# Cross-attention kernel: a rebuilt first 50 microseconds, with 18 products of zeros at TensorE's start

## The chip, the cores and the metric

One core of one Trainium2 chip. The metric is the device time of one execution in microseconds (us). The kernel before takes 872.8 us, the median of three runs (872.53 to 872.92).

## What is computed

Inputs: x of 16 x 56 x 128, a context of 16 x 1500 x 128, a mask of 16 x 56 x 1500 (all true here). Everything is float32.

```python
n  = layernorm(x)
q, k, v = (einsum('...i,hio->...ho', a, W) for a, W in ((n, Wq), (ctx, Wk), (ctx, Wv)))   # 16 heads of 64
p  = softmax(q @ k.T / sqrt(56) + (0 if mask else -inf))       # 56 x 1500 for each head and batch
x  = x + concat(p @ v) @ Wo
h  = layernorm(x)
x  = x + ffn_layer(h)    # rmsnorm, causal self-attention (16 heads of 8), then 8 experts of 448, two chosen per row
```

## The kernel before, in words

**Folding.** Queries and keys are never projected apart. `fold_weights(0, g)` multiplies Wq and Wk of four heads into `a_w` (four groups of heads, taken in `FOLD_ORDER` = 3, 0, 1, 2, one bank of PSUM each); `fold_weights(1, g)` does the same with Wv and Wo into `b_w`. Groups 0 and 1 lie on the lower 64 partitions of the weight tiles, groups 2 and 3 on the upper 64; groups 3 and 0 need the first half of the load (semaphore `s_wqk`), groups 1 and 2 the second (`s_wqk2`). `fold_queries(pair, k)` multiplies the normalised rows `xnT` of two batches by four heads of `a_w`. ScalarE takes the result as a high part (`q_hi`, `take_queries`), VectorE the remainder (`q_lo`, `split_queries`). Context keys (`kT_hi`, `kT_lo`) and values (`v_hi`, `v_lo`) are split in the same way, and each product is three matmuls: high x high, low x high, high x low.

**Tiles and chunks.** A batch has 896 rows (16 heads x 56), which are 7 tiles of 128, and 1500 context positions, which are 3 chunks of 500: 21 chunks of scores per batch. `score(b, d)` makes chunk d (three matmuls of 128 x 500) into one of two PSUM banks. VectorE's `mask_scores` adds the mask's bias, writes it to `p_rows` and keeps the row minimum; after three chunks of a tile `join_minima` closes it. ScalarE's `exponentials` does 128 x 1500 with its sum, VectorE's `invert` one reciprocal, GpSimd's `normalise` the scaling. GpSimd also makes the bias rows (`mask_bias`) and `v_lo`.

**Steps.** `step(b)` runs 24 units u for each batch on every engine: TensorE turns (`turn`) a block of 125 positions of the 4 (units 0 to 11) or 3 (units 12 to 23) tiles, makes one chunk of scores of batch b + 1, and adds the values' product of the unit two before (`weigh`). ScalarE and VectorE split each turned block into `p_hi` and `p_lo` (`high_part`, `low_part`). Unit 0 waits for four normalised tiles of batch b (`s_p`), unit 12 for all seven. In batches 1 and later, tiles 4 to 6 are exponentiated, inverted and normalised inside the batch's own step (`EXP_OWN`, `INVERT_OWN`, `NORMALISE_OWN`), and chunks are taken over four tiles at a time. In batch 0 they go tile by tile, and all seven tiles are done ahead of step 0.

**The head** is what stands ahead of step 0: the DMAs on the SyncE queue in the order x, weights (four parts), identity, keys 0, three masks, values 0, two masks, the weights for `b_w`, keys 1, more masks; VectorE's layernorm of x (`xn`); TensorE's four weight folds, eight transposes of `xn`, three query folds, then 21 chunks of scores of batch 0 with the fourth query fold after chunk 5 (`QUERIES_AT`) and the four folds of `b_w` after chunks 9, 12, 15 and 18 (`WEIGHTS_FOLD_AT`). Every engine takes its own instructions strictly as written, so an instruction that waits holds all that stand behind it. `s_xn` counts normalised pairs, `s_xT_used` copies of `xnT`, `s_masked` masked chunks: `score` n waits until n - 1 chunks are masked.

Of the kernel before, what the change touches and what calls it, by code (L numbers as in the profile page):

```python
# [14 lines left out]
B, SQ, D = 16, 56, 128  # L15
SK = 1500
H, DH = 16, 64
# [17 lines left out]
LOW = 32  # L35
NA, LAG_E = 5, 4
# [72 lines left out]
QUERIES_AT, QUERIES_SPLIT_AT = {5: 3}, {1: 2, 5: 3}  # L109
# [24 lines left out]
def xattn_ffn_kernel(nc: bass.Bass, t, out):  # L134

    ctx, cross, folding = ExitStack(), ExitStack(), ExitStack()
    with ctx:
# [223 lines left out]
        def _(sp):  # L361
            sp.wait_ge(s_set, 1)
            for half in range(2):
                sp.dma_start(x_rows[ROW2 * half:ROW2 * half + SQ, :, :],
                             t["x"].rearrange("(t two) q d -> two q t d", two=2)[half]).then_inc(s_x, 16)
            for part, loaded in enumerate((s_wqk, s_wqk2)):
                sp.dma_start(w_q[:, part], t["wqT"][:, part]).then_inc(loaded, 16)
                sp.dma_start(w_k[:, part], t["wkT"][:, part]).then_inc(loaded, 16)
# [72 lines left out]
        def _(pe):  # L441

            def fold_weights(which, g):

                part, rows = g in (1, 2), slice(DH * (g >= 2), DH * (g >= 2) + DH)
                w1, w2 = (w_vo[:, 0], w_vo[:, 1]) if which else (w_q, w_k)
                if which:
                    pe.wait_ge(s_wvo, 32)
                    pe.wait_ge(s_q_lo, 4)
                    if g >= 2:  # L450
                        pe.wait_ge(s_folded, len(banks) + g - 1)
                else:
                    pe.wait_ge((s_wqk, s_wqk2)[part], 32)
                o = misc[g % 2] if which else banks[g]
                for k in range(HEADS_FOLD):
                    mm = nc.tensor.matmul(o[:, k * D:(k + 1) * D], w1[rows, part, k, :], w2[rows, part, k, :],
                                          start=True, stop=True)
                mm.then_inc(s_fold, 1)

# [330 lines left out]
            for g in FOLD_ORDER:  # L790
                fold_weights(0, g)

            pe.wait_ge(s_const, 16)
            for i in range(PAIRS):
                pe.wait_ge(s_xn, i + 1)
                mm = nc.tensor.transpose(pT[i // 4][:, (i % 4) * D:(i % 4) * D + D], xn[:, i, :], ident[:])
                if i % 4 == 3:
                    mm.then_inc(s_xT, 1)

            pe.wait_ge(s_folded, len(banks))  # L800
            pe.wait_ge(s_xT_used, 2)
# [1060 lines left out]
```

## Time and profile before

| | before |
|---|---|
| median of three runs | 872.8 us (872.53 to 872.92) |
| the profiled execution's own time | 872.8 us |
| its span, first to last instruction | 870.7 us |
| TensorE busy | 845.4 us, 97% of the span |
| VectorE, ScalarE, GpSimd busy | 618.0, 562.5, 580.1 us |
| first slice of 21.8 us: TensorE, VectorE, ScalarE, GpSimd busy | 4, 5, 3, 2 tenths |
| second and third slice: TensorE busy | 9, 8 tenths |

How to read it: the time of an execution is the span and 2.1 us around it. A slice is a fortieth of the span. An engine's busy share is an average, and idle time of an engine that others do not wait for costs nothing. PE is TensorE's matmul side, PEld its weight loads, DVE VectorE, ACT ScalarE, POOL GpSimd, SP SyncE. A float32 matmul of the folds is two instructions in the trace, one of the scores or a transpose is one.

### The profile page before, as it was taken

To read this page: it belongs to the slowest core of one execution; us is meant where nothing else is said; L and a number is where in the kernel's file an instruction comes from. 1 tells how busy PE (TensorE), PEld (TensorE's weight loads), DVE (VectorE), ACT (ScalarE), POOL (GpSimd) and SP (SyncE) were. 2 spreads that over 40 slices of the span, in tenths; PEclk is the share of its full clock that TensorE was granted. 3 is DMA by queue.
4 is the path that set the end of the run, shared out by engine and by line. 5 is a ranking of instruction groups with operands and counts; after the bars stand their busy time and mean duration, and the time that the engine had idled before them with its cause. 6 is when DMAs were issued, how large, how long until landed. Compare 5 with 4: busy or idle time off the path is not lost. (4 is left out here: it accounts for less than half of the span.)

```text
span 870.7 us, 15516 instructions
## 1 busy us (share of the span) xinstructions
PE 845.4 (97%) x5324; PEld 740.4 (85%) x5324; DVE 618.0 (71%) x1722; ACT 562.5 (65%) x1095; POOL 580.1 (67%) x517
## 2 busy tenths in 40 slices
PE   4989999999999999999999999999999999999997
PEld 4679898988898889889988989898989977978796
DVE  5677776768776867786777777777777767677654
ACT  3547675767576757675666667666766676765653
POOL 2756676875687568757775777577757675556554
PEclk9999999999999999999999999999999999999999
DMA  7250213131312131213121211121121040300000
GB/s 242 74 153 28 98 37 107 27 107 28 107 28 95 33 113 28 84 42 107 37 74 52 95 48 65 61 84 51 63 64 47 34 153 2 127 1 1 1 12 11
DMA packets 26769, 57.02 MB, mean 65 GB/s; under 512 B 3460, under 2 KB 20724, under 8 KB 26692
## 3 DMA queue, kind: packets, MB, share of 16 engines
q1 hardware_dynamic: 26692, 56.05, 19.9%
q8 instruction: 42, 0.69, 0.3%
q14 instruction: 35, 0.29, 0.1%
HBM read 55.58 MB, written 0.46 MB: 64 GB/s over the span
## 5 line engine op out<-in xcount | busy, mean ns | idle before, releaser
L1214 DVE TENSOR_TENSOR p_lo<-pT,p_hi 125x512 fp32r<-125x512 f32 (+1 forms) x384 | 239.1, 623 | 163.2 <-ACT p_hi L884 161.2
L884 ACT CAST p_hi<-pT 125x512 fp32r<-125x512 f32 (+1 forms) x384 | 203.8, 534 | 211.0 <-PE pT L498 208.3
L1640 POOL TENSOR_SCALAR p_rows<-p_rows,inv 128x1500 f32<-128x1500 f32 x112 | 171.4, 1531 | 149.7 <-DVE inv L1209 148.3
L1195 DVE CUSTOM_DVE_ANT_0 p_rows<-scores,bias_rows 128x500 f32<-128x500 f32 x336 | 224.7, 669 | 7.2 <-PE scores L487 7.0
L498 PEld LDWEIGHTS pT<-ident,p_rows 128*125 128x125 f32 x1344 | 195.9, 187 | 24.4 <-DVE p_lo L1214 9.9
L498 PE MATMUL pT<-ident,p_rows 128*125 128x128 f32 x1344 | 212.5, 274 | 2.5 <-DVE p_lo L1214 2.5
L1633 POOL TENSOR_SCALAR bias_rows<-raw_mask 128x1500 bf16<-128x1500 uint8 x112 | 161.4, 1441 | 29.0 <-DVE xn L1156 11.7
L875 ACT ACTIVATE p_rows<-p_rows,min_all 128x1500 f32<-128x1500 f32 x112 | 174.0, 1554 | 9.6 <-DVE min_all L1204 9.5
L485 PE MATMUL scores<-kT_hi,q_hi 128*128 128x500 f32 x336 | 158.4, 471 | 3.7 <-DVE min_part L1195 1.5
L513 PE MATMUL outT<-p_hi,v_hi 125*128 125x512 f32 (+1 forms) x384 | 147.2, 383 | 0.3 <-DVE p_lo L1214 0.3
L515 PE MATMUL outT<-p_hi,v_lo 125*128 125x512 f32 (+1 forms) x384 | 140.4, 366 | 0.0
L514 PE MATMUL outT<-p_lo,v_hi 125*128 125x512 f32 (+1 forms) x384 | 140.3, 365 | 0.0
L486 PE MATMUL scores<-kT_hi,q_lo 128*128 128x500 f32 x336 | 130.6, 389 | 0.0
L487 PE MATMUL scores<-kT_lo,q_hi 128*128 128x500 f32 x336 | 130.4, 388 | 0.0
L1762 POOL TENSOR_TENSOR act_lo<-act_f,act_hi 128x448 fp32r<-128x448 f32 x56 | 65.8, 1180 | 55.9 <-ACT act_hi L1058 55.9
L514 PEld LDWEIGHTS outT<-p_lo,v_hi 125*128 125x128 f32 x384 | 73.1, 190 | 12.1
L513 PEld LDWEIGHTS outT<-p_hi,v_hi 125*128 125x128 f32 x384 | 72.2, 188 | 12.9 <-DVE p_lo L1214 0.7
L515 PEld LDWEIGHTS outT<-p_hi,v_lo 125*128 125x128 f32 x384 | 72.1, 188 | 8.6
L487 PEld LDWEIGHTS scores<-kT_lo,q_hi 128*128 128x128 f32 x336 | 63.1, 188 | 12.9
L1625 POOL TENSOR_TENSOR kT_lo<-raw_kT,kT_hi 128x500 fp32r<-128x500 f32 x42 | 53.1, 1265 | 27.2 <-ACT kT_hi L852 26.0
L1619 POOL TENSOR_TENSOR v_lo<-raw_v,v_hi 125x384 fp32r<-125x384 f32 x64 | 65.2, 1021 | 7.4 <-ACT v_hi L860 5.6
L485 PEld LDWEIGHTS scores<-kT_hi,q_hi 128*128 128x128 f32 x336 | 63.5, 189 | 7.8 <-issue 2.8
(219 smaller groups left out, 1178.9 us busy)
## 6 DMA issues: line engine op xcount, KB each, us to landing
raw_mask<-in_mask SPq DMA_DIRECT2D x112, 187.5 KB, 2.4
raw_kT<-in_ctxT SPq DMA_DIRECT2D x16, 750.0 KB, 4.3
raw_v<-in_ctx SPq DMA_DIRECT2D x16, 750.0 KB
up_raw<-in_w_up SPq DMA_DIRECT2D x4, 896.0 KB, 5.4
down_raw<-in_w_down SPq DMA_DIRECT2D x4, 448.0 KB, 6.2
w_q<-in_wqT SPq DMA_DIRECT2D x2, 256.0 KB, 4.3
w_k<-in_wkT SPq DMA_DIRECT2D x2, 256.0 KB, 5.3
w_vo<-in_wvT SPq DMA_DIRECT2D x1, 512.0 KB, 5.1
```

The costliest lines, as they stand in the source:

```text
L485: nc.tensor.matmul(o, q_hi[q][:, i, :], kT_hi[:, ks], start=True, stop=False)
L487: nc.tensor.matmul(o, q_hi[q][:, i, :], kT_lo[:, ks], start=False, stop=True).then_inc(s_scores, 1)
L498: mm = nc.tensor.transpose(pT[n % 2][0:KT, i * TR:(i + 1) * TR], p_rows[slot][:, j * KT:(j + 1) * KT], ident[:])
L513: nc.tensor.matmul(o, v_hi[:, vs], p_hi[w][:, 0:cols], start=(j == 0), stop=False)
L514: nc.tensor.matmul(o, v_hi[:, vs], p_lo[w][:, 0:cols], start=False, stop=False)
L515: nc.tensor.matmul(o, v_lo[:, vs], p_hi[w][:, 0:cols], start=False, stop=(j == NT - 1)).then_inc(s_pv, 1)
L875: nc.scalar.activation(p[:], p[:], ACT.Exp, scale=-1.0, bias=min_all[:, n:n + 1], accum_out=den[:, n:n + 1]).then_inc(s_exp, 1)
L884: nc.scalar.copy(p_hi[n % NP][:, 0:cols], pT[n % 2][0:KT, 0:cols]).then_inc(s_p_hi, 1)
L1195: nc.vector.tensor_tensor_reduce(out=p_rows[n % SLOTS][:, c * CH:(c + 1) * CH], in0=scores[g % 2][0:TR, 0:CH], in1=bias_rows[mask % MASKS] ...
L1214: nc.vector.tensor_tensor(p_lo[n % NP][:, 0:cols], pT[n % 2][0:KT, 0:cols], p_hi[n % NP][:, 0:cols], ALU.subtract).then_inc(s_p_lo, 1)
L1633: nc.gpsimd.tensor_scalar(bias_rows[n % MASKS][:], raw_mask[n % RAW_MASKS][:], -BIG, BIG, ALU.mult, ALU.add) \
L1640: nc.gpsimd.tensor_scalar(p[:], p[:], inv[:, n:n + 1], 1.0, ALU.mult, ALU.mult).then_inc(s_p, 1)
```

## The change

Ten edits, all in the head or in step 0:

- SyncE issues the first quarter of the weights ahead of x, without the wait for the cleared `x_rows`.
- TensorE waits for GpSimd's two memsets, then makes 18 products of zeros (112 rows, 64 x 128) into a PSUM bank that nothing reads.
- The weight folds alternate between the two groups that lie on different halves of the partitions (`fold_two`).
- Pair 0 is transposed by itself, copied by VectorE between its third and fourth pair of `xn`, and two query folds follow at once; the other seven pairs are transposed after these and copied by ScalarE.
- Key chunks and query groups of batch 0 are split alternately on ScalarE and VectorE; the third key chunk is split ahead of the third query group.
- The fourth query fold moves from after chunk 5 to after chunk 1, the low parts of the third and fourth query group to after chunks 0 and 2 of `mask_scores`.
- On ScalarE the first piece of the values stands ahead of the fourth query group, the other three between exponentials; on GpSimd the four `v_lo` stand between mask biases and normalisations.
- Chunks 12 to 20 of batch 0 go over tiles 4 to 6, as in the later batches, and these tiles' exponentials, inversions and normalisations move into step 0.
- ScalarE takes the `b_w` folds after the fourth exponential; the first two key chunks of batch 1 are split between these.
- The third key chunk of batch 1 is split in step 0, its low part on GpSimd.

```diff
+WARM = 18
 def chunk(b, d):
-    if b == 0:
+    if b == 0 and d < FIRST:
         return d // NCH, d % NCH
...
-    return CHUNKS - NCH + c if b == 0 else FIRST + 3 * c + 2
+    return FIRST + 3 * c + 2
...
-QUERIES_AT, QUERIES_SPLIT_AT = {5: 3}, {1: 2, 5: 3}
+QUERIES_AT, QUERIES_SPLIT_AT = {1: 3}, {0: 2, 2: 3}
...
-            sp.wait_ge(s_set, 1)
-            for half in range(2):
-                sp.dma_start(x_rows[...], ...).then_inc(s_x, 16)
             for part, loaded in enumerate((s_wqk, s_wqk2)):
                 sp.dma_start(w_q[:, part], t["wqT"][:, part]).then_inc(loaded, 16)
+                if part == 0:
+                    sp.wait_ge(s_set, 1)
+                    for half in range(2):
+                        sp.dma_start(x_rows[...], ...).then_inc(s_x, 16)
                 sp.dma_start(w_k[:, part], t["wkT"][:, part]).then_inc(loaded, 16)
...
+            def fold_two(ga, gb):
+                part = ga in (1, 2)
+                pe.wait_ge((s_wqk, s_wqk2)[part], 32)
+                for k in range(HEADS_FOLD):
+                    for g in (ga, gb):
+                        rows = slice(DH * (g >= 2), DH * (g >= 2) + DH)
+                        mm = nc.tensor.matmul(banks[g][:, k * D:(k + 1) * D], w_q[rows, part, k, :], w_k[rows, part, k, :],
+                                              start=True, stop=True)
+                        if k == HEADS_FOLD - 1:
+                            mm.then_inc(s_fold, 1)
+            def turn_x(first, end):
+                for i in range(first, end):
+                    pe.wait_ge(s_xn, i + 1)
+                    mm = nc.tensor.transpose(pT[i // 4][...], xn[:, i, :], ident[:])
+                mm.then_inc(s_xT, 1)
...
-            for g in FOLD_ORDER:
-                fold_weights(0, g)
+            pe.wait_ge(s_clear, 2)
+            for _ in range(WARM):
+                nc.tensor.matmul(misc[1][0:2 * GROUP, 0:128], v_ones[:], v_heads[:, 0, 0:2, :], start=True, stop=True)
+            fold_two(*FOLD_ORDER[0:2])
+            fold_two(*FOLD_ORDER[2:4])
             pe.wait_ge(s_const, 16)
-            for i in range(PAIRS):
-                ...
+            turn_x(0, 1)
+            pe.wait_ge(s_xT_used, 1)
+            for k in range(2):
+                pe.wait_ge(s_folded, k + 1)
+                fold_queries(0, k)
+            turn_x(1, 4)
+            turn_x(4, PAIRS)
             pe.wait_ge(s_folded, len(banks))
-            pe.wait_ge(s_xT_used, 2)
-            for k in range(3):
-                fold_queries(0, k)
+            fold_queries(0, 2)
...
-                    if b and u in own:
+                    if u in own:
                         exponentials(b, 4 + own.index(u))
...
             for i in range(PAIRS):
                 nc.vector.tensor_scalar(xn[:, i, :], ...).then_inc(s_xn, 1)
-            for half in range(2):
-                dve.wait_ge(s_xT, half + 1)
-                nc.vector.tensor_copy(xnT[:, 4 * half:4 * half + 4, :], pT[half][:]).then_inc(s_xT_used, 1)
+                if i == 2:
+                    dve.wait_ge(s_xT, 1)
+                    nc.vector.tensor_copy(xnT[:, 0, :], pT[0][:, 0:D]).then_inc(s_xT_used, 1)
...
-            for k in range(2):
-                split_queries(0, k)
+            for c in range(2):
+                split_first_keys(0, c)
+                split_queries(0, c)
+            split_first_keys(0, 2)
...
-            for c in range(NCH):
+            for c in range(2):
                 split_first_keys(1, c)
-            invert(0, TILES - 1)
```

What stands ahead of step 0 on ScalarE before: the weights' folds (L843), all key chunks (L852), then query groups (L867) and value pieces (L860), then the exponentials (L875), with the `b_w` folds (L841) between them.

```order
L852 CAST kT_hi<-raw_kT 128x500 x3
L867 CAST q_hi<-misc 128x112
L867 CAST q_hi<-misc 128x2x7x8
L867 CAST q_hi<-misc 128x112
L867 CAST q_hi<-misc 128x2x7x8
L860 CAST v_hi<-raw_v 125x384
L867 CAST q_hi<-misc 128x2x112 x2
L860 CAST v_hi<-raw_v 125x384
L867 CAST q_hi<-misc 128x2x112 x2
L860 CAST v_hi<-raw_v 125x384 x2
L875 ACTIVATE p_rows,den<-p_rows,min_all 128x1500
L867 CAST q_hi<-misc 128x2x112 x2
```

The same place after the change (L871 keys, L886 queries, L1107 the copies of `xnT`, L879 values, L894 exponentials):

```order
L871 CAST kT_hi<-raw_kT 128x500
L886 CAST q_hi<-misc 128x2x112 x2
L871 CAST kT_hi<-raw_kT 128x500
L1107 COPY xnT<-pT 128x384
L1107 COPY xnT<-pT 128x512
L886 CAST q_hi<-misc 128x2x112 x2
L879 CAST v_hi<-raw_v 125x384
L886 CAST q_hi<-misc 128x2x112 x2
L894 ACTIVATE p_rows,den<-p_rows,min_all 128x1500
L879 CAST v_hi<-raw_v 125x384
L894 ACTIVATE p_rows,den<-p_rows,min_all 128x1500
```

The two copies of `xnT` have come in, and the first value piece, which waits for the load of the values, stands ahead of the fourth query group and of every exponential. (Ahead of these rows stand, in the change, the first key chunk and the first query group.)

VectorE between the last chunk of batch 0 and the first `p_lo`, before (L1204 closes a tile, L1209 inverts, L1167 key chunks of batch 1, L1214 `p_lo`, L1195 `mask_scores`):

```order
L1195 ISA p_rows,min_part<-scores,bias_rows 128x500
L1195 ISA min_part 128x1
L1204 TENSOR_REDUCE min_all<-min_part 128x1
L1209 RECIPROCAL inv<-den 128x1
L1167 TENSOR_TENSOR kT_lo<-raw_kT,kT_hi 128x500 x3
L1209 RECIPROCAL inv<-den 128x1
L1214 TENSOR_TENSOR p_lo<-pT,p_hi 125x512
```

and after the change:

```order
L1215 ISA p_rows,min_part<-scores,bias_rows 128x500
L1215 ISA min_part 128x1
L1224 TENSOR_REDUCE min_all<-min_part 128x1
L1190 TENSOR_TENSOR kT_lo<-raw_kT,kT_hi 128x500 x2
L1234 TENSOR_TENSOR p_lo<-pT,p_hi 125x512
```

One of three key chunks and both reciprocals, each of which waits for an exponential, are gone from there.

## Rows read from the trace of the kernel before

**Rows 1.** Stretches: length, busy time (instructions) of PE, PEld, DVE, ACT, POOL; granted clock, DMA share, GB/s.

```profile
0.00:8.50 8.50, 0.01 (x1) 0.01 (x1) 3.34 (x18) 1.28 (x1) 0.82 (x6) 1.00 0.64 182
...
95.00:145.00 50.00, 50.00 (x296) 44.70 (x295) 35.29 (x99) 34.01 (x63) 36.13 (x28) 1.00 0.28 91
```

**Rows 2.** Timeline of the SyncE queue: start, length, engine, line, DMA.

```profile
1.96 0.88 SPq L364 DMA_DIRECT2D x_rows<-in_x  x2
2.88 0.44 SPq L367 DMA_DIRECT2D w_q<-in_wqT  x1
...
7.49 0.34 SPq L379 DMA_DIRECT2D raw_v<-in_ctx  x1
```

**Rows 3.** DMA issues between 2.8 and 5.2 us: size, us from issue to landing.

```profile
w_q<-in_wqT SPq DMA_DIRECT2D x1, 256.0 KB, 4.0
...
w_k<-in_wkT SPq DMA_DIRECT2D x1, 256.0 KB, 5.1
...
ident<-in_ident SPq DMA_DIRECT2D x1, 64.0 KB, 5.2
```

**Rows 4.** Timeline of TensorE: start, time to the end, line, output<-inputs, count, [idle before <-releaser].

```profile
8.49 1.43 PE L456 MATMUL outT<-w_k,w_q 64*128 64x128 f32 x5 [8.49 <-DMA w_k<-in_wkT]
10.30 2.34 PE L456 MATMUL scores<-w_k,w_q 64*128 64x128 f32 x10
14.23 1.97 PE L796 MATMUL pT<-ident,xn 128*128 128x128 f32 x8
17.07 2.02 PE L470 MATMUL misc<-xnT,a_w 128*128 128x120 f32 x16 [0.88 <-DVE xnT L1161]
```

**Rows 5.** Timeline of VectorE: layernorm, and a query group's low part.

```profile
6.00 1.64 DVE L1152 BATCH_NORM_STATS2 stats<-x_rows 128x6 f32<-128x128 f32 x8 [4.07 <-DMA x_rows<-in_x]
10.78 2.14 DVE L1156 TENSOR_SCALAR xn<-x_rows,moments,nrm 128x128 f32<-128x128 f32 x8
19.13 0.81 DVE L1179 TENSOR_TENSOR q_lo<-misc,q_hi 128x112 fp32r<-128x112 f32 x4
```

**Rows 6.** Timeline of ScalarE: first query group, first value piece.

```profile
18.23 0.72 ACT L867 CAST q_hi<-misc 128x112 fp32r<-128x112 f32 x4 [1.79 <-PE misc L470]
20.13 0.51 ACT L860 CAST v_hi<-raw_v 125x384 fp32r<-125x384 f32 x1 [1.18 <-DMA raw_v<-in_ctx]
```

**Rows 7.** Key chunks' low parts by line, in two stretches: count, ns min/median/max.

```profile
L1167 DVE TENSOR_TENSOR kT_lo<-raw_kT,kT_hi x3: 667/667/1184, 16.8 to 18.5; 128x500 fp32r<-128x500 f32 x3
...
L1167 DVE TENSOR_TENSOR kT_lo<-raw_kT,kT_hi x3: 659/670/1917, 46.7 to 47.9; 128x500 fp32r<-128x500 f32 x3
```

**Rows 8.** Timeline of GpSimd: a memset, the first biases, the normalisation at 46.9 us.

```profile
1.19 0.15 POOL L1723 MEMSET v_ones<- 112x64 f32 x1
...
13.02 4.49 POOL L1633 TENSOR_SCALAR bias_rows<-raw_mask 128x1500 bf16<-128x1500 uint8 x3 [11.68 <-DVE xn L1156]
...
46.88 2.38 POOL L1640 TENSOR_SCALAR p_rows<-p_rows,inv 128x1500 f32<-128x1500 f32 x1 [2.24 <-DVE inv L1209]
```

**Rows 9.** Timeline of VectorE: `mask_scores` of chunks 3, 5, 6 and 20 of batch 0.

```profile
25.66 0.68 DVE L1195 CUSTOM_DVE_ANT_0 p_rows<-scores,bias_rows 128x500 f32<-128x500 f32 x1
...
27.38 0.68 DVE L1195 CUSTOM_DVE_ANT_0 p_rows<-scores,bias_rows 128x500 f32<-128x500 f32 x1
...
29.63 0.66 DVE L1195 CUSTOM_DVE_ANT_0 p_rows<-scores,bias_rows 128x500 f32<-128x500 f32 x1
...
45.83 0.68 DVE L1195 CUSTOM_DVE_ANT_0 p_rows<-scores,bias_rows 128x500 f32<-128x500 f32 x1
```

**Rows 10.** Timeline of TensorE: `turn` of units 0, 4 and 5 of batch 0.

```profile
45.63 0.60 PE L498 MATMUL pT<-ident,p_rows 128*125 128x128 f32 x4
...
54.45 0.60 PE L498 MATMUL pT<-ident,p_rows 128*125 128x128 f32 x4
...
56.27 0.60 PE L498 MATMUL pT<-ident,p_rows 128*125 128x128 f32 x4
```

**Rows 11.** Timeline of ScalarE: an exponential of one tile, in the step of batch 1.

```profile
97.57 1.55 ACT L875 ACTIVATE p_rows<-p_rows,min_all 128x1500 f32<-128x1500 f32 x1
```

More of the change, by code:

```diff
@@ L441, in _, with fold_outputs @@
         def _(pe):
-            def fold_weights(which, g):
+            def fold_outputs(g):
                 part, rows = g in (1, 2), slice(DH * (g >= 2), DH * (g >= 2) + DH)
[L446 to L454, printed above, removed]
+                pe.wait_ge(s_wvo, 32)
+                pe.wait_ge(s_q_lo, 4)
+                if g >= 2:
+                    pe.wait_ge(s_folded, len(banks) + g - 1)
                 for k in range(HEADS_FOLD):
-                    mm = nc.tensor.matmul(o[:, k * D:(k + 1) * D], w1[rows, part, k, :], w2[rows, part, k, :],
-                                          start=True, stop=True)
+                    mm = nc.tensor.matmul(misc[g % 2][:, k * D:(k + 1) * D], w_vo[rows, 0, part, k, :],
+                                          w_vo[rows, 1, part, k, :], start=True, stop=True)
                 mm.then_inc(s_fold, 1)
+            def fold_two(ga, gb):
[11 more added lines that the diff above has]
+                    pe.wait_ge(s_xn, i + 1)
+                    mm = nc.tensor.transpose(pT[i // 4][:, (i % 4) * D:(i % 4) * D + D], xn[:, i, :], ident[:])
+                mm.then_inc(s_xT, 1)
             def fold_queries(pair, k):
@@ L962, in step @@
                         self_attention(b, u)
-                    if b and u == 0 and not last:
+                    if u == 0 and not last:
                         split_keys(b + 1, NCH - 1)
                     own = EXP_LAST if last else EXP_OWN
-                    if b and u in own:
+                    if u in own:
                         exponentials(b, 4 + own.index(u))
@@ L1168, in split_first_keys @@
                     .then_inc(s_kT_lo, 1)
-            for c in range(NCH):
-                split_first_keys(0, c)
             def split_queries(pair, k):
@@ L1201, in join_minima @@
                 n = TILES * b + i
-                done = NCH * i + NCH if b == 0 else (FIRST - 4 + i if i < 4 else CHUNKS - TILES + i) + 1
+                done = NCH * i + NCH if b == 0 and i < 4 else (FIRST - 4 + i if i < 4 else CHUNKS - TILES + i) + 1
                 dve.wait_ge(s_masked, CHUNKS * b + done)
@@ L1444, in step @@
                     own = INVERT_LAST if last else INVERT_OWN
-                    if b and u in own:
+                    if u in own:
                         invert(b, 4 + own.index(u))
@@ L1462, in _ @@
                     split_queries(0, QUERIES_SPLIT_AT[d])
-                if d % NCH == NCH - 1:
-                    join_minima(0, d // NCH)
-                    if d > NCH:
-                        invert(0, d // NCH - 1)
-            for c in range(NCH):
+                i, c = chunk(0, d)
+                if c == NCH - 1:
+                    join_minima(0, i)
+                if NCH < d <= FIRST + NCH and d % NCH == NCH - 1:
+                    invert(0, d // NCH - 1)
+            for c in range(2):
                 split_first_keys(1, c)
-            invert(0, TILES - 1)
             for b in range(B):
@@ L1706, in step @@
                         nc.gpsimd.memset(o_pair[:, :, SQ:ROW2], 0.0).then_inc(s_o_set, 1)
-                    if b and u == 1:
+                    if u == 1:
                         split_keys(b + 1, NCH - 1)
```

55 lines of the change are left out of this document (28 added, 27 removed).

## The prediction, made before the change was run

> **What bounds the kernel now.** I read the stretches first: between 95 and 145 us TensorE is busy for 50.00 us of 50.00 [rows 1], and so it is in all later stretches. From step 0 on the time is TensorE's own work, which the change leaves alone. So the head decides: whatever brings the steady pace of step 0 forward is gained whole, and nothing else counts. As the mark I take the fourth unit's `turn`, at 54.45 us; the fifth follows 1.82 us later, which is the pace from there on [rows 10]. Then I read the engines' timelines back from the mark to see which wait ends last at each place.
>
> In the head before, three things follow each other. TensorE starts at 8.49, when the weights land, and its folds keep it until 14.2, though `xn` is there from 10.78 on [rows 4, 5]. The queries are then folded at 17.07, and chunk 3 of the scores is masked at 25.66 [rows 4, 9]. From there the ping-pong of `score` and `mask_scores` runs to chunk 20 at 45.83, with the four folds of `b_w` in it. Last come closing work and the low parts of three key chunks, and the mark [rows 9, 10].
>
> **The change part by part.**
>
> *Start.* In the queue a first weight quarter goes ahead of x; it is issued before x can be (x waits for the memset, 1.96). So x is issued when it was, and I let it land when it did, at 6.00 [rows 2, 5]. The first `w_k` takes the place that `w_q` had: 2.88 + 4.0 = 6.9 instead of about 3.4 + 5.1 = 8.5 [rows 2, 3]. The identity, fifth behind 2.88 at 0.48 each, landed at about 4.8 + 5.2 = 10.0 and comes one place earlier, 9.5 [rows 2, 3].
>
> *The products.* They begin when the memsets end, at 1.34 [rows 8], and are 36 instructions. Ten fold instructions took 2.34 us, sixteen query-fold instructions 2.02 us, with 120 columns against 128 [rows 4]: about 0.22 against 0.13 us each, nearly 2 to 1. The eight transposes, 1.97 us, go with the slow ones, and four later ones take 0.60 [rows 4, 10]. The profile shows a granted clock of 1.00 even from 0 to 8.5 [rows 1], where TensorE did nothing, so in this head I go by the lengths: 1.2 GHz up to the transposes, 2.4 GHz from 17.07 on. The products take 36 x 0.22 = 7.9 us at the slow pace, to 9.3, or 4.6 us at the fast one, to 6.0. They stand ahead of weights that land at 6.9, so they may delay the folds by up to 2.4 us. I take 9.3, the clock up about then: before, it came between 5.7 us (the transposes' start) and 8.6 us behind the first matmul, at 8.49.
>
> *The folds.* Alternating halves of the partitions lets both halves of the array work at once: 16 x 0.22 = 3.5 us slow, half of that fast. From 9.3 they end at 11.2 fast. The other input of the next step is the first pair of `xn`, done at about 11.05 [rows 5]. So the products cost nothing here in the fast case: the layernorm covers them. The fold itself, 5.7 us before, goes off the path.
>
> *First queries.* Transpose (0.4), copy by VectorE (0.2): the first query fold starts at 12.0 instead of 17.07. Eight instructions are 0.9 us; ScalarE took the group 18.23 - 17.07 = 1.16 us after its start [rows 4, 6], here 13.15. VectorE meanwhile finishes `xn`, 0.26 us a pair [rows 5], at 13.4. Then alternate a key chunk (0.67, median) and a query group (0.81) [rows 5, 7].
>
> Here a cost comes in that I take from the extremes of rows 7. A key chunk's low part took 1184 ns when it began at 16.85, beside the third bias, which ran to 17.51: its 0.53 us began only there. At 47.9 one took 1917 ns, and the normalisation beside the first two took 2.38 instead of 1.5 [rows 7, 8]. So the two engines took turns whole. In the new order chunks 1 and 2 fall among the three biases (1.5 us each [rows 8]): chunk 0 13.4 to 14.05, bias 0 to 15.5, chunk 1 to 16.05, query group 1 to 16.75, bias 1 to 17.5, chunk 2 to 18.1. The Trainium skill, SBUF — State Buffer, section on SBUF's two sides, states that VectorE and GpSimd hold a shared port pair as an exclusive lock for a whole instruction, VectorE's with two SBUF inputs among them; by that rule the new interleaving is worse than the old, and the trace agrees.
>
> Chunk 0 of the scores then starts at 16.8; chunk 0 is masked from 18.1, query group 2's low part and chunk 1 follow (0.69 and 0.68), chunk 2 ends at 20.7.
>
> *Fourth query group.* VectorE now needs it ahead of chunk 3, and on ScalarE it stands behind the first value piece, which waits for the values. They landed at 20.1, with 1.18 us of waiting [rows 6]. They are issued 0.47 us earlier, so they land between 19.65 and 20.1; I take 19.9. Piece 0.4, query group 0.6, low part 0.69: chunk 3 is masked at 21.65. That is 1 us later than VectorE is free, and it is the last wait of this stretch. **First term: 25.66 - 21.65 = -4.0 us.**
>
> *Chunks 3 to 20.* Before: 45.83 - 25.66 = 20.17 us for 17 chunks. From chunk 5 to 6 passed 29.63 - 27.38 = 2.25 us, against (27.38 - 25.66)/2 = 0.86 a chunk, since the fourth query fold and split stood there [rows 9]. They have moved to where it waits anyway. **Second term: -1.4 us.** The `b_w` folds stand where they stood. Work newly on the path of the masks is GpSimd's: bias, normalisation and `v_lo` are 1.5 + 1.5 + 1.0 = 4.1 us a tile, from 20.3 on, so bias 6 comes at 36.5 and chunk 18 wants it at about 37.6, and the fourth normalisation ends at 38.1 against a first `turn` at about 40. Both have over 1 us to spare, so I cost them at nothing; without that cover each us late is a us lost.
>
> *Into step 0.* Chunk 20 is masked at 25.66 - 4.0 + 20.17 - 1.4 = 40.4. Before, the mark came 54.45 - 45.83 = 8.6 us behind it. Of that goes one key chunk (0.6), the collision that made another 1917 ns (1.25, since GpSimd's normalisations stand elsewhere), and ScalarE's last exponential ahead of `p_hi`. What comes in is an exponential in unit 1, 1.55 us with 0.19 for the sum [rows 11], ahead of the third `p_hi`. Setting them off in the units' order gives the mark 6.9 us behind chunk 20. **Third term: -1.7 us**, between -0.5 (the exponential costs what the rest saves) and -2.3.
>
> Sum: -7.1 us. The profiled execution took 872.8 us (span 870.7 and 2.1 around it), the same as the median of the runs. 872.8 - 7.1 = 865.7. I round to **865.8 us**.
>
> **The rivals.**
>
> *The clock comes up late.* Zeros on 64 columns may not raise it; before, folds of 64 partitions ran slow for all of their 5.7 us. Then the products end at 9.3, slow folds at 12.9, the first query fold starts at 13.7 instead of 12.0, and if it is slow too, at twice its 0.9 us. Chunk 2 is masked 1.7 to 3.3 us later; of that 1 us is covered by the wait for the values. With the lock pushing one more key chunk behind a bias: 867.6, at worst 868.8. For: the old head. Against: 7.9 us of unbroken matmuls, where the old one had 5.7 and then transposes. The Trainium skill, TensorE: Matmul & The Clock Gate, Part 1, states that the array's default is the halved clock and activity releases it; by that the products work, and the halved pace of the first folds agrees.
>
> *The values land late.* They lie in 125 rows of 6 KB; the earlier order of weights may not help them, and `v_hi`, the query group and each exponential behind it shift as they do. At 20.6 and with GpSimd's spare 1 us gone: 867.3.
>
> *Slower.* Tiles 4 to 6 have moved into step 0: three exponentials of 1.74 us at units 1, 4, 6, their normalisations at 4, 7, 9 behind two biases and a key chunk. Unit 12 starts at 47.5 + 8 x 1.82 = 62.1 and waits for the seventh tile. I get its normalisation done at 59. It decides from 62.1 on, and makes the kernel slower than before from 69.2: each of the three then must have lost over 3 us to its neighbours. With 12 us lost, 62.1 - 59 are free and 9 are paid: 874.7. Against: batches 1 and later run this very order with TensorE never idle [rows 1].
>
> *It doesn't do what it says:* the head shrinks, but step 0 starts with empty pipelines and ScalarE's exponentials give most back: 870.9.
>
> **How the numbers follow.** The forecast 0.58 (864.3 to 867.0), late clock 0.22, late values 0.11, given back 0.05, slower 0.04. The range holds the first three: 864.2 to 868.8. A measurement here can tell 0.2%, 1.7 us, from no change: faster means under 871.1. Faster 0.91, within 0.05, slower 0.04.
>
> **What would show it.** Right: products from 1.4 to about 9, fast folds, a query fold at 12, ScalarE waiting for the values ahead of the fourth query group, chunk 3 masked near 21.7, chunk 20 near 40.4, the mark near 47.4. Wrong: TensorE idle after the mark; a slow query fold; chunk 3 bound by anything other than the values; a `b_w` fold, bias 6 or `s_p` named as what TensorE waits for.

## The result, and where the time went

The changed kernel takes **866.5 us** (median of four runs, 865.45 to 867.36), the kernel before beside it 872.9 us (872.53 to 875.22): a ratio of 0.9919, with an interval of 0.9907 to 0.9932. The forecast of 865.8 us is 0.7 us too low. The profiled execution of after took 866.1 us, with a span of 864.3 us against 870.7: 6.4 us less.

First the stretches of the changed kernel (columns as in [rows 1]). The first three come from one answer, the last from another.

```profile
7.10:13.80 6.70, 4.86 (x56) 4.34 (x55) 6.22 (x36) 2.77 (x7) 0.08 (x1) 1.00 0.78 289
13.90:17.20 3.30, 3.30 (x17) 3.30 (x17) 3.17 (x9) 2.98 (x9) 3.22 (x2) 0.50 0.44 158
17.30:22.00 4.70, 4.60 (x26) 3.67 (x26) 3.73 (x13) 1.70 (x5) 3.23 (x4) 1.00 0.70 242
...
95.00:145.00 50.00, 50.00 (x300) 44.79 (x298) 35.70 (x105) 31.57 (x59) 33.78 (x28) 1.00 0.25 82
```

The last row answers to [rows 1]: TensorE is as full as before, so the gain is made ahead of it. The other three hold the surprise. The clock came up early, as the products were meant to bring about, and was taken away again between 13.9 and 17.2 us, when the query folds ran. That it came up early is read from lengths and not from the 1.00 of the first row, which the profile shows from 0 on, as in [rows 1]: the products' instructions last 417 ns (median) up to 6.4 us and 272 ns from 7.1 us on.

TensorE's timeline of the changed kernel, against [rows 4] and [rows 10] (of 32 fold rows the first and the last):

```profile
1.40 6.88 PE L810 MATMUL misc<-v_heads,v_ones 112*64 112x128 f32 x36 [1.40 <-POOL v_ones L1747]
8.21 0.37 PE L466 MATMUL outT<-w_k,w_q 64*128 64x128 f32 x1
...
9.99 0.27 PE L466 MATMUL scores<-w_k,w_q 64*128 64x128 f32 x1
11.71 0.30 PE L475 MATMUL pT<-ident,xn 128*128 128x128 f32 x1 [1.45 <-DVE xn L1180]
12.40 2.47 PE L488 MATMUL misc<-xnT,a_w 128*128 128x120 f32 x16 [0.38 <-DVE xnT L1184]
14.66 1.70 PE L475 MATMUL pT<-ident,xn 128*128 128x128 f32 x7
16.15 1.59 PE L488 MATMUL misc<-xnT,a_w 128*128 128x120 f32 x8
17.50 0.48 PE L503 MATMUL scores<-kT_hi,q_hi 128*128 128x500 f32 x1
...
40.75 0.60 PE L516 MATMUL pT<-ident,p_rows 128*125 128x128 f32 x4
...
48.08 0.60 PE L516 MATMUL pT<-ident,p_rows 128*125 128x128 f32 x4
49.90 0.60 PE L516 MATMUL pT<-ident,p_rows 128*125 128x128 f32 x4
```

The first query fold starts at 12.40 instead of 17.07. It waits for a copy of `xnT`, whose transpose waited 1.45 us for the layernorm: the folds are off the path. Seven transposes take 1.70 us, where eight took 1.97 at the slow pace. The mark, unit 4's turn, is at 48.08 instead of 54.45, 6.37 us earlier: that is the whole gain of the span.

VectorE's timeline of the changed kernel, against [rows 5], [rows 7] and [rows 9]: the layernorm, the three low parts of the key chunks, the masks of chunks 0, 2, 3, 5, 6 and 20, and ahead of chunk 3 the fourth query group's low part.

```profile
6.44 1.64 DVE L1176 BATCH_NORM_STATS2 stats<-x_rows 128x6 f32<-128x128 f32 x8 [4.51 <-DMA x_rows<-in_x]
...
11.22 0.86 DVE L1180 TENSOR_SCALAR xn<-x_rows,moments,nrm 128x128 f32<-128x128 f32 x3
...
13.54 0.67 DVE L1190 TENSOR_TENSOR kT_lo<-raw_kT,kT_hi 128x500 fp32r<-128x500 f32 x1
...
15.07 0.96 DVE L1190 TENSOR_TENSOR kT_lo<-raw_kT,kT_hi 128x500 fp32r<-128x500 f32 x1
...
16.56 1.30 DVE L1190 TENSOR_TENSOR kT_lo<-raw_kT,kT_hi 128x500 fp32r<-128x500 f32 x1
18.46 0.68 DVE L1215 CUSTOM_DVE_ANT_0 p_rows<-scores,bias_rows 128x500 f32<-128x500 f32 x1 [0.60 <-PE scores L505]
...
20.72 0.68 DVE L1215 CUSTOM_DVE_ANT_0 p_rows<-scores,bias_rows 128x500 f32<-128x500 f32 x1 [0.37 <-PE scores L505]
...
21.32 0.68 DVE L1199 TENSOR_TENSOR q_lo<-misc,q_hi 128x224 fp32r<-128x224 f32 x2
...
21.98 0.67 DVE L1215 CUSTOM_DVE_ANT_0 p_rows<-scores,bias_rows 128x500 f32<-128x500 f32 x1
...
23.71 0.68 DVE L1215 CUSTOM_DVE_ANT_0 p_rows<-scores,bias_rows 128x500 f32<-128x500 f32 x1 [0.45 <-PE scores L505]
...
24.57 0.66 DVE L1215 CUSTOM_DVE_ANT_0 p_rows<-scores,bias_rows 128x500 f32<-128x500 f32 x1
...
41.06 0.67 DVE L1215 CUSTOM_DVE_ANT_0 p_rows<-scores,bias_rows 128x500 f32<-128x500 f32 x1
```

Read against the sum of the prediction:

| term | foretold | measured |
|---|---|---|
| 1: chunk 3 masked | 25.66 to 21.65, -4.0 | 25.66 to 21.98, -3.7 |
| 2: chunks 3 to 20 | 20.17 to 18.8, -1.4 | 41.06 - 21.98 = 19.08, -1.1 |
| 3: chunk 20 to the mark | 8.6 to 6.9, -1.7 | 48.08 - 41.06 = 7.02, -1.6 |
| sum | -7.1 | -6.4 |

In the second term the fourth query fold went as foretold: chunk 5 to 6 took 24.57 - 23.71 = 0.86 us instead of 2.25. Some 0.3 us were paid later, between chunks 6 and 20: 41.06 - 24.57 = 16.49 against 45.83 - 29.63 = 16.20.

Last, ScalarE and GpSimd of the changed kernel, against [rows 6] and [rows 8]:

```profile
18.63 0.51 ACT L879 CAST v_hi<-raw_v 125x384 fp32r<-125x384 f32 x1 [0.26 <-DMA raw_v<-in_ctx]
20.02 0.59 ACT L886 CAST q_hi<-misc 128x224 fp32r<-128x224 f32 x2 [0.88 <-PE misc L488]
```

```profile
13.72 5.45 POOL L1657 TENSOR_SCALAR bias_rows<-raw_mask 128x1500 bf16<-128x1500 uint8 x3 [12.37 <-DVE xn L1180]
...
37.11 1.53 POOL L1664 TENSOR_SCALAR p_rows<-p_rows,inv 128x1500 f32<-128x1500 f32 x1
...
58.08 1.53 POOL L1664 TENSOR_SCALAR p_rows<-p_rows,inv 128x1500 f32<-128x1500 f32 x1 [0.59 <-DVE inv L1229]
```

The values landed at 18.6, not 19.9, and held ScalarE for 0.26 us; the fourth query group then waited 0.88 us for TensorE. The group was ready at 20.6, and VectorE took its low part at 21.32 without a wait, right behind chunk 2, for which it had waited 0.37 us for TensorE. So the values were not the last wait of the stretch. The three biases took 5.45 us instead of 4.49, the counterpart of the key chunks' 0.96 and 1.30. The fourth normalisation ends at 38.6 (foretold 38.1), ahead of the first turn at 40.75. The seventh ends at 59.6 (foretold 59), ahead of unit 12 at 48.08 + 8 x 1.82 = 62.6.

### The profile page after: what moved, and what is told of

It reads as the page before. It is cut to its first block and busy times, and to the rows that moved or that the text cites. A ratio compares the mean times of both kernels' runs of the same rounds, so it can differ in the third digit from the quotient of the medians.

```text
span 864.3 us, 15591 instructions
## 1 busy us (share of the span) xinstructions
PE 848.6 (98%) x5360; PEld 744.1 (86%) x5360; DVE 615.3 (71%) x1720; ACT 563.5 (65%) x1097; POOL 582.4 (67%) x518
## 5 line engine op out<-in xcount | busy, mean ns | idle before, releaser
L894 ACT ACTIVATE p_rows<-p_rows,min_all 128x1500 f32<-128x1500 f32 x112 | 174.1, 1554 | 4.0 <-DVE min_all L1224 4.0
```

Of the source, the lines that this page charges most:

```text
L894: nc.scalar.activation(p[:], p[:], ACT.Exp, scale=-1.0, bias=min_all[:, n:n + 1], accum_out=den[:, n:n + 1]).then_inc(s_exp, 1)
```

## The experiments

Twelve more kernels, each timed against the kernel before on the same chip (medians 873.2 in the first batch, 873.4 in the second, 873.3 in the third). Masked chunk 3, masked chunk 20 and unit 4's turn are the three marks of the terms above.

| kernel | us (lowest to highest) | ratio to before | marks |
|---|---|---|---|
| the change | 866.5 (865.45-867.36) | 0.9919 [0.9907, 0.9932] | 21.98, 41.06, 48.08 |
| no products | 867.2 (865.71-867.6) | 0.9927 [0.9915, 0.9939] | 22.40, 41.45, 48.49 |
| products alone | 873.9 (873.07-875.82) | 1.0009 [1.0, 1.0018] | 27.06, 47.23, 55.84 |
| gap filled | 865.6 (865.18-866.17) | 0.9911 [0.9898, 0.9925] | 21.26, 40.30, 47.33 |
| move alone | 870.7 (870.57-872.15) | 0.9976 [0.9966, 0.9987] | 25.21, 45.48, 52.52 |
| x first | 865.7 (865.49-866.18) | 0.9914 [0.9901, 0.9928] | 21.29, 40.35, 47.38 |
| x first, gap filled | 866.1 (865.91-866.18) | 0.9917 [0.9904, 0.9931] | 21.77, 40.83, 47.87 |
| bias held | 865.9 (865.7-866.19) | 0.9915 [0.9902, 0.9929] | 21.28, 40.30, 47.32 |
| folds not alternating | 865.9 (865.42-867.23) | 0.9918 [0.9904, 0.9931] | 21.18, 40.24, 47.26 |
| head alone | 869.2 (868.04-870.08) | 0.9947 [0.9933, 0.9961] | 22.06, 41.04, 49.66 |
| short layernorm | 865.0 (864.54-865.25) | 0.9899 [0.9884, 0.9915] | 21.15, 40.18, 47.20 |
| short layernorm, fourth group first | 863.9 (863.69-864.1) | 0.9887 [0.9872, 0.9903] | 19.63, 38.72, 45.74 |
| gap filled, fourth group first | 865.6 (865.29-866.02) | 0.9908 [0.9892, 0.9923] | 21.51, 40.57, 47.60 |

### Are the products worth anything, and what took the clock away?

**No products**: the changed kernel without them.

```diff
-            pe.wait_ge(s_clear, 2)
-            for _ in range(WARM):
-                nc.tensor.matmul(misc[1][0:2 * GROUP, 0:128], v_ones[:], v_heads[:, 0, 0:2, :], start=True, stop=True)
```

> The changed kernel without the 18 products of zeros; everything else as in the change. Theory A (the products pay because they raise TensorE's clock before the weights are there): the folds start about 7.9 us, when the weights land, run at half pace for some 3.7 us, and the first query fold and the transposes are slow as well, so the first chunk of scores starts 1 to 2 us later than in the changed kernel: 867.5 to 868.5 us. Theory B (the layernorm and the wait for the values cover all of it, and the clock falls again at 13.85 us in any case): within 0.3 us of the changed kernel, 866.1 to 866.8 us.

Its stretches:

```profile
10.50:13.80 3.30, 1.69 (x17) 1.33 (x14) 3.09 (x15) 1.69 (x4) 0.00 (x0) 1.00 0.55 213
13.90:17.20 3.30, 3.30 (x18) 3.30 (x17) 3.17 (x10) 2.72 (x10) 2.98 (x2) 0.50 0.40 140
```

The interval of its ratio overlaps with that of the change. In the profiles its marks stand 0.4 us behind those of the change, and its x landed at 6.86 instead of 6.44, 0.4 us later: nothing clear is left for the products. Its median of 867.2 lies between the two ranges that I had set. The products had hastened the folds, which nobody waited for in the profiled execution. The same loss of the clock from 13.9 on shows here without them.

**Products alone**: the kernel before, with the 18 products ahead of its old folds.

```diff
+            pe.wait_ge(s_clear, 2)
+            for _ in range(18):
+                nc.tensor.matmul(misc[1][0:2 * GROUP, 0:128], v_ones[:], v_heads[:, 0, 0:2, :], start=True, stop=True)
             for g in FOLD_ORDER:
                 fold_weights(0, g)
```

> The kernel before with only the 18 products put ahead of its folds. Theory A (in the old head the values' landing at 20.1 us holds the second query group on ScalarE, whatever TensorE does before): folds end near 12 instead of 14.2 us, the first chunk of scores still starts near 22, 872.5 to 873.0 us. Theory C (slow folds bounded the old head): 2 us less, 870.5 to 871.0 us.

Its stretches, and its third query fold:

```profile
6.70:20.20 13.50, 9.08 (x76) 7.79 (x75) 12.12 (x42) 4.93 (x12) 4.93 (x3) 1.00 0.80 276
20.30:27.00 6.70, 5.67 (x15) 4.15 (x15) 3.47 (x11) 2.52 (x9) 4.22 (x5) 0.50 0.57 214
27.10:31.00 3.90, 3.86 (x20) 2.72 (x19) 2.73 (x10) 1.86 (x4) 1.00 (x1) 1.00 0.20 51
```

```profile
19.36 1.29 PE L470 MATMUL misc<-xnT,a_w 128*128 128x120 f32 x8 [3.13 <-DVE q_lo L1182]
```

Its key chunks' low parts on VectorE, and its first value piece on ScalarE:

```profile
13.98 4.60 DVE L1170 TENSOR_TENSOR kT_lo<-raw_kT,kT_hi 128x500 fp32r<-128x500 f32 x3
```

```profile
19.81 0.51 ACT L863 CAST v_hi<-raw_v 125x384 fp32r<-125x384 f32 x1 [3.73 <-DMA raw_v<-in_ctx]
```

This gained nothing: 0.9 thousandths slower, less than 0.2%. The early clock made folds and query folds fast (the first query fold started at 14.21 instead of 17.07), but of the 2.86 us nothing was left at chunk 0, and three things took it. VectorE's three low parts now fell among the biases and took 4.60 us instead of 2.36 (two of them 1.90 us each), so that the first query group's low part came only 0.63 us earlier (18.50 instead of 19.13); this is TensorE's wait of 3.13 us. Then ScalarE waited for the values until 19.81, and the second group's low part came 0.32 us earlier (20.85 instead of 21.17). Then the clock was halved from 20.3 to 27.0, through the first chunks of scores: chunk 0 was masked at 23.31 instead of 22.96, and chunk 3 at 27.06 instead of 25.66. So the early clock was spent on the turn-taking and the values before it was taken back. The wait for the values had been expected, the slow scores had not: 873.9 us lies above both ranges.

**Gap filled**: the change, with six more products between the folds and the first transpose.

```diff
             fold_two(*FOLD_ORDER[2:4])
+            for _ in range(6):
+                nc.tensor.matmul(misc[1][0:2 * GROUP, 0:128], v_ones[:], v_heads[:, 0, 0:2, :], start=True, stop=True)
```

> The changed kernel with 6 more products of zeros between the weight folds and the first transpose, where TensorE sat idle for 1.45 us. Theory A (the clock's fall at 13.85 us comes from the idle stretches from 10.3 us on, and the slow transposes and third query fold cost the first chunk 0.6 to 0.8 us): no fall, first chunk at 16.8 instead of 17.5 us, 865.7 to 866.0 us. Theory B (covered): 866.2 to 866.8 us with or without the fall.

Its stretch where the change was slow, and TensorE's timeline:

```profile
13.90:17.20 3.30, 2.85 (x22) 2.45 (x22) 3.17 (x9) 3.29 (x11) 3.22 (x2) 1.00 0.44 160
```

```profile
11.72 0.30 PE L475 MATMUL pT<-ident,xn 128*128 128x128 f32 x1 [0.20 <-DVE xn L1182]
12.41 2.04 PE L488 MATMUL misc<-xnT,a_w 128*128 128x120 f32 x16 [0.38 <-DVE xnT L1186]
14.29 0.93 PE L475 MATMUL pT<-ident,xn 128*128 128x128 f32 x7
15.31 1.12 PE L488 MATMUL misc<-xnT,a_w 128*128 128x120 f32 x8
```

The transpose begins at the same 11.7 in both, and what differs behind it is the clock: 0.93 us for seven transposes instead of 1.70, the third fold 1.12 instead of 1.59. Scores begin at 16.79 instead of 17.50, and the 0.7 us stay up to the mark (47.33 against 48.08). Idle time ahead of the first transpose shrank from 1.45 us to 0.20 and the clock stayed at 2.4 GHz. In the medians the step is 0.9 us, within the intervals. All 17 executions of the four kernels of full computation that fill this gap lie between 865.18 and 866.19; the 13 of the change, of "no products" and of "folds not alternating" reach from 865.42 to 867.6.

The mean granted clock of every execution was taken too, and it says how often the clock fell. The four executions of the change have 0.998, 0.998, 0.997 and 0.996, at 865.45, 866.10, 866.82 and 867.36 us; the second is the profiled one. All 17 with the gap filled have 0.999 or 1.000. By this the clock fell in every execution of the change, and for longer in the two slowest. It does not explain "no products": its four executions without a profile have 0.999 or 1.000 and take 865.71 to 867.56 us. A clock that comes up late doesn't show in this mean (before, the folds run at half pace and the profile shows 1.00), so that cause stays open.

The other profiles agree. With 1.23 us of idle time ahead of that transpose (no products), 1.45 (the change) and 1.72 (head alone) the clock fell at 13 to 14 us; in the eight kernels of the new head with 1.00 or less it did not. These are single traces, so I draw no limit from them.

The Trainium skill, TensorE: Matmul & The Clock Gate, Part 1, calls the penalty of the ramp, the slow stretch at the start, under 1% of a typical kernel's span. The 0.7 us here come from a second slow stretch; they are 0.08% of the span, within that figure, and still over a tenth of all that this change gained.

### The third term: the move into step 0

**Move alone**: the kernel before, with tiles 4 to 6 and the third key chunk moved into step 0, the old head kept (of its diff the place of the chunks, and one of the three moved operations).

```diff
-    if b == 0:
+    if b == 0 and d < FIRST:
...
-                    if b and u in NORMALISE_OWN:
+                    if u in NORMALISE_OWN:
```

> The kernel before with only the later part of the change: chunks 12 to 20 over tiles 4 to 6, the exponentials, inversions and normalisations of these tiles and the third key chunk of batch 1 moved into step 0; the head up to chunk 11 as before. Theory A (this part is worth the third term alone, 1.2 to 1.9 us): 870.9 to 871.6 us. Theory D (it is worth nothing alone, since the exponential in unit 1 gives back what it frees): 872.4 to 873.0 us.

**Head alone**: the changed kernel with that move undone.

```diff
-    if b == 0 and d < FIRST:
+    if b == 0:
...
-                    if u in NORMALISE_OWN:
+                    if b and u in NORMALISE_OWN:
```

> The changed kernel with one part undone: the tiles 4 to 6 and the third key chunk are back ahead of step 0, so that only the new head and the products are left of the change. Theory A (the head and the move into step 0 are two gains that add): the first two terms stay, -4.0 and -1.4 in the prediction and about -4.8 together in the profile of the changed kernel, and the third goes. The kernel with the move alone took 870.7, 2.4 below before, so this one takes 867.5 to 869.0, and its fourth turn comes 8.3 to 8.7 us behind chunk 20 instead of 7.0. Theory G (given back: with the tiles ahead of step 0 the head's gain is spent waiting, since ScalarE's seven exponentials or the last folds of b_w bind there): 870.5 to 872, with the wait for step 0 put down to ScalarE. Theory N (the move is worth nothing once the head is short): 865.5 to 866.9.

TensorE's turn of unit 4 in each, the move alone first:

```profile
52.52 0.60 PE L498 MATMUL pT<-ident,p_rows 128*125 128x128 f32 x4
```

```profile
49.66 0.60 PE L516 MATMUL pT<-ident,p_rows 128*125 128x128 f32 x4
```

The move alone has the mark 52.52 - 45.48 = 7.04 us behind chunk 20, as the change has (7.02). The head alone has it 49.66 - 41.04 = 8.62 behind, as before (8.62). So the third term is 1.6 us, whichever head it stands with. The low parts ahead of step 0 show what was freed. In the change they are

```profile
41.85 1.26 DVE L1190 TENSOR_TENSOR kT_lo<-raw_kT,kT_hi 128x500 fp32r<-128x500 f32 x2
```

1.26 us for two, where before three took 3.08, one of them the 1917 ns of [rows 7]; in the head alone one takes 1920 ns again. What the exponential inside the step took back of these 1.82 us no run separates. In the ratios the parts give 2.4 and 5.3 thousandths, 7.7 together, and the change 8.1: they add, and nothing was given back. The head alone came out at 869.2, just above the 869.0 that I had set as its upper end; its two slowest executions, 869.91 and 870.08, have a mean granted clock of 0.995, the profiled one, 868.04, has 0.998.

### What bounds the new head

**x first**: x stands ahead of the first weights in the queue again.

```diff
+            sp.wait_ge(s_set, 1)
+            for half in range(2):
+                sp.dma_start(x_rows[ROW2 * half:ROW2 * half + SQ, :, :],
+                             t["x"].rearrange("(t two) q d -> two q t d", two=2)[half]).then_inc(s_x, 16)
 ...
-                if part == 0:
-                    sp.wait_ge(s_set, 1)
-                    for half in range(2):
-                        sp.dma_start(x_rows[ROW2 * half:ROW2 * half + SQ, :, :],
-                                     t["x"].rearrange("(t two) q d -> two q t d", two=2)[half]).then_inc(s_x, 16)
```

> The changed kernel with the DMAs in the old order, x ahead of all weights; products as in the change. In the changed kernel x landed at 6.44 us, at 6.0 before. Theory E (the head hangs on the layernorm of x, and the weights have time): x lands 0.4 us earlier, the first query fold starts at about 12.0 instead of 12.4, and 0.4 us come off: 865.7 to 866.2 us. Theory F (the weights' landing counts): the folds start at 8.4 instead of 8.2 and end later, 866.5 to 867.0 us.

**x first, gap filled**: both edits.

> Both: x ahead of the weights, and 6 products of zeros between the folds and the first transpose, so that the clock stays up. Theory E: the two gains add, 0.4 us below the kernel with the filler alone (865.6): 865.0 to 865.3 us. If the filler now delays the transpose (folds end 10.2, filler 11.7, the first pair is normalised at 11.1) the gain is lost: 865.5 to 865.8 us.

x landed at 6.46 and 6.38, against 6.44 in the change: its place in the queue decided nothing. What moved was the weights. In "x first" the first fold waited for `w_k` until 8.71, so that its folds ended closer to the transpose, the clock stayed up, and the kernel came out with the marks of "gap filled". That was no gain of x, though 865.7 is what I had expected of one. With both edits the folds waited until 9.64 for the second half, and the six products behind them delayed the transpose to 12.19: the filler stood in the way, and the mark came at 47.87. The 866.1 us lie above both expected ranges.

**Bias held**: "gap filled", with GpSimd's second bias held until the three key chunks are split.

```diff
                 if n == 1:
+                    pool.wait_ge(s_kT_lo, NCH)
```

> The kernel with the filler, and GpSimd's second mask bias held back until the three key chunks of batch 0 are split, so that the third of these stands beside no instruction of GpSimd's. Theory L (the two engines exclude each other, and it is on the path as the prediction had it): the third key chunk takes 0.67 instead of 1.30 us and chunk 0 of the scores is masked 0.6 us earlier, 865.0 us. Theory M (the same 0.67, but TensorE's chunk 0 ends only then, so nothing moves): 865.4 to 865.8 us. If the third key chunk still takes 1.3 us, the exclusion is not the cause.

```profile
16.57 0.67 DVE L1192 TENSOR_TENSOR kT_lo<-raw_kT,kT_hi 128x500 fp32r<-128x500 f32 x1
```

The third low part took 0.67 instead of 1.30 us once no bias ran beside it. Chunk 0 was masked at 17.74 instead of 17.80, chunk 3 at 21.28 instead of 21.26: the two engines do take turns, but in this head not on the path.

**Folds not alternating**: the two loops of `fold_two` exchanged, so that each group is folded whole.

```diff
-                for k in range(HEADS_FOLD):
-                    for g in (ga, gb):
+                for g in (ga, gb):
+                    for k in range(HEADS_FOLD):
```

> The changed kernel with each half's two weight folds one group after the other, as in the kernel before, instead of alternating. The folds end at about 10.9 instead of 10.2 us. Theory E (they are off the path, the first pair of xn comes at 11.5): no difference beyond 0.3 us, 866.1 to 866.8 us, or a little less if the shorter gap keeps the clock up. Theory G (alternation is a part of the gain): 0.7 us more, 867.2 us.

The folds ended at 11.63 - 1.00 = 10.6 instead of 10.3, still ahead of the transpose at 11.63, and chunk 3 was masked at 21.18. The alternation is worth nothing while the layernorm comes later.

**Short layernorm**: the change, but the statistics and the inverse root are taken of pair 0 alone and used for all eight; the statistics of seven pairs are left out.

```diff
-            then(*[nc.vector.bn_stats(stats[:, i, :], x_rows[:, i, :]) for i in range(PAIRS)])
-            variances(0, PAIRS)
+            then(nc.vector.bn_stats(stats[:, 0, :], x_rows[:, 0, :]))
+            variances(0, 1)
```

> The changed kernel, but the statistics of the layernorm and its inverse root are computed of the first pair of rows alone and used for all eight pairs: this leaves out the statistics of seven pairs, seven of the eight BN_STATS and aggregations, and normalises their rows with the wrong moments, so it computes another result in the same order. VectorE's chain from the landing of x to the end of xn is about 2.0 us shorter. Theory L (the new head is bound by the layernorm of x, since the folds, their alternation and the order of x in the queue were worth nothing): the first transpose starts 1.5 to 2.0 us earlier, at about 10 us, right behind the folds, and chunk 0 is masked at 16.2 to 17. Then the values, which landed at 18.6 to 18.7, stand ahead of the fourth query group on ScalarE, so that chunk 3 is masked at 20.5 to 21.0 instead of 21.3, and the time is 864.3 to 865.4. Theory K (key chunks, biases or the granted clock bind the head, not the layernorm): chunk 0 is masked no earlier than 17.4 and the time is 865.5 to 866.6.

**Short layernorm, fourth group first**: besides, on ScalarE:

```diff
             take_queries(0, 2)
-            split_values(0, 0)
             take_queries(0, 3)
+            split_values(0, 0)
```

> The kernel with the shortened layernorm, and besides the fourth query group stands ahead of the first value piece on ScalarE. It leaves out the same statistics. Theory V (with a short layernorm the landing of the values is the next bound, as the prediction had it for the changed kernel): chunk 3 is masked 0.4 to 1.0 us earlier than with the short layernorm alone, at 19.6 to 20.2, and the time is 0.3 to 1.0 lower, 863.5 to 864.6. Theory W (the values are hidden even then; VectorE's own work, masks, low parts and key chunks, binds the scores): the same as the short layernorm alone, within 0.3 us.

VectorE with the short layernorm (the mask of chunk 0, and the fourth group's low part ahead of chunk 3), and ScalarE in the same kernel:

```profile
16.15 0.67 DVE L1217 CUSTOM_DVE_ANT_0 p_rows<-scores,bias_rows 128x500 f32<-128x500 f32 x1
...
20.48 0.69 DVE L1201 TENSOR_TENSOR q_lo<-misc,q_hi 128x224 fp32r<-128x224 f32 x2 [1.43 <-ACT q_hi L888]
```

```profile
19.44 0.51 ACT L881 CAST v_hi<-raw_v 125x384 fp32r<-125x384 f32 x1 [3.89 <-DMA raw_v<-in_ctx]
```

VectorE with the fourth group first, chunk 3:

```profile
19.63 0.67 DVE L1217 CUSTOM_DVE_ANT_0 p_rows<-scores,bias_rows 128x500 f32<-128x500 f32 x1
```

The layernorm's chain is the bound of the new head: with 2 us off it the first transpose began at 10.05, just as the folds ended, and chunk 0 came forward by 17.80 - 16.15 = 1.65 us against "gap filled". Then the wait of the prediction appeared. ScalarE stood 3.89 us for the values, VectorE 1.43 us for ScalarE, and chunk 3 was masked at 21.15, hardly earlier than with the full layernorm (21.26) and later than the 21.0 that I had set as the upper end, since the values landed at 19.44. With the order on ScalarE exchanged it is at 19.63, and 1.46 us are gained at the mark (1.1 in the medians, a little over the 1.0 I had expected).

**Gap filled, fourth group first**: that same exchange in the full computation.

> The full computation: the changed kernel with the six products in the gap between the folds and the first transpose (865.57 before), and the fourth query group ahead of the first value piece on ScalarE. It tests the step of the prediction that chunk 3 waits for the values. If it does, chunk 3 is masked earlier than 21.26 by what the wait was, 0.5 to 1.0 us, and the time is 864.6 to 865.1. If it does not (my theory now: ScalarE's wait of 1.52 us for the values ended at 18.7, 0.6 us ahead of the third query group's low part, so it cost nothing), chunk 3 is masked at 21.2 to 21.3 and the time is 865.3 to 865.9; the first exponential could only come later.

865.6 us, the same as "gap filled" at 865.6 (ratios 0.9908 and 0.9911). Chunk 3 was masked at 21.51; x had landed 0.2 us later. With the full layernorm the values are hidden.

## Why the prediction held, and which steps did not

- **What bounds the kernel**: right, but "so it is in all later stretches" was too much. TensorE is full from 56 to 600 us in every profile; between 600 and 840 us it is idle for 5.4 us before and 5.5 us in the change. The stretch is alike in both, and the gain at the mark (6.37 us) is the gain of the span (6.4).
- **Start**: x landed at 6.44 instead of 6.00, and between 6.35 and 6.86 in the head's variants. I let a DMA land when it did once; that cost 0.4 us of the first term. The first weights, which I had at 6.9, landed at 7.42 in "no products", where nothing hides it.
- **The products**: they took 6.88 us, not 7.9, since the clock rose at about 7. They "cost nothing here", as I wrote, and also bring nothing that these runs can tell.
- **The folds**: right. Done by 10.3 instead of 11.2, which gained nothing, because the layernorm ends last.
- **First queries**: the fold started at 12.40 (foretold 12.0, the 0.4 us of x). The turn-taking of VectorE and GpSimd came at about the sizes I had taken (1.2 and 1.35 us by my times), 0.96 and 1.30 against 0.67 us, but not on the path; I had let it set when chunk 0 is masked. On the path it was in "products alone".
- **The clock**: this step failed. I weighed only whether it comes up late, and gave that 0.22. It came up early and fell back at 13.9, since I had not followed what TensorE does between the folds and the first transpose. It cost 0.7 us at the mark in the profiled execution, and by the mean granted clocks it happened in all four.
- **Fourth query group**: this step failed too. "Chunk 3 waits for the values" was wrong: they landed at 18.6, and the last wait was TensorE's chain of folds and chunks. I took their landing as 19.9 from one execution. The sum was wrong besides: the wait was not worth the 1 us that I gave it. The low part's 0.69 us follows chunk 2 in any case, which puts chunk 3 at 20.7 + 0.69 = 21.4 without any wait, only some 0.2 us ahead of my 21.65. That chunk 3 came out within 0.3 us of its place is luck, errors against each other: a clock that cost 0.7 us and an x that came 0.4 late, against this wait and some 0.5 us by which the steps up to chunk 2 were shorter than I had them (in "gap filled" chunk 2 was done at 20.59, where I had 20.7, though x came 0.45 late). The short layernorm shows the foretold wait where it would bind.
- **Second term**: the mechanism was right, the size 0.3 us too large. The fourth query fold gave 1.39 us. Chunks 6 to 20, which I had taken over unchanged, took 0.3 longer.
- **Third term**: right in size (1.6 for 1.7), and shown twice. The key chunk and the collision gave 3.08 - 1.26 = 1.82 us, where I had 0.6 + 1.25.
- **Rivals**: the slower case had 3 us to spare at unit 12. Nothing was given back. Of "late clock" the mechanism did not occur; the fall that did cost 0.7 us, below its 1.8 to 3.0. That rival also leaned on the 1 us of cover by the values, of which only 0.2 was there, so its worst case should have been 0.8 us higher than 868.8. "Late values" did not occur in the change, and its 867.3 does not follow from what is written: values 0.7 us later give 866.5.

Open: whether the products are worth anything (the intervals of the change and "no products" overlap, and their x landed 0.4 us apart), and why four of the five executions of "no products" take over 866.8 us. A version that keeps the layernorm whole but ends pair 0 earlier was not tried.

The best kernels of the full computation are "gap filled" with either order on ScalarE, 865.6 us; their intervals overlap with that of the change.

## What to carry to other kernels

Products that keep TensorE's clock up are worth something only where they reach up to the work that is waited for. Placed at the very start, with a pause behind them, they speed up what nobody waits for, and the clock may be gone when it counts; so look for the idle time between the warm-up and the first matmul on the path. Ask also what the earlier work will newly run beside: in "products alone" 2.2 of the 2.9 us that the clock gave went to low parts that fell among the biases. And when a head is bound by a chain of transfers, take each landing as a range over several profiles: here single landings moved by half a us to one, more than the parts that were being weighed.

## What the runs showed of the hardware

- An early clock can be lost again behind a short pause. In the change the products' pace rose at about 7 us, TensorE stood idle for 1.45 us before 11.71, and from 13.9 to 17.2 us the granted clock was 0.50, although TensorE was at work again from 12.40.
- Landings vary without any edit that concerns them: x at 6.35 to 6.86 us, and the values' first cast on ScalarE, which waited for them, at 18.63 in the change, 18.70 in "gap filled" and 19.44 with the short layernorm.
- VectorE's subtraction with two inputs and GpSimd's bias take turns: 0.67 us alone, 0.96 and 1.30 us beside a bias in the change, 1.90 us twice in "products alone", and the three biases 5.45 us in the change instead of 4.49. The Trainium skill, SBUF — State Buffer, section on SBUF's two sides, states the exclusive lock by which this is so; "bias held" agrees, with 0.67.
